# Weights split once in an earlier stage, one-pass sine, FFN norm on ScalarE, bias as a matmul row, X copied by DMA

**Profiler page.** One profiled execution on the slowest core, in us unless ns is written; L12 is line 12 of the kernel. 1 busy time (PEld: TensorE's weight loads), 2 busy tenths in 40 slices (PEclk: granted clock), 3 DMA queues, 4 the chain that ended last, 5 costly groups with the idle time before them and its releaser, 6 DMA issues. The chain is left out here.

```text
span 5129.9 us, 175146 instructions
## 1 busy us (share of the span) xinstructions
PE 4355.0 (85%) x70208; PEld 3374.6 (66%) x70208; DVE 4164.4 (81%) x6496; ACT 3012.5 (59%) x5346; POOL 2948.1 (57%) x1813
## 2 busy tenths in 40 slices
PE   5796899999489888888888887988889889888895
PEld 3564677788267666667666666766666666666674
DVE  5343899997798879889888888989889889888884
ACT  3463333332366667677667666767667667666662
POOL 0001666664576657666666666666666666666661
PEclk9797899999799989999899999999999999999997
DMA  0000000000132322222232222232223232223222
GB/s 20 14 0 22 1 0 0 0 0 1 57 71 53 66 61 60 64 62 53 59 75 60 54 65 60 58 75 53 54 59 73 58 67 54 61 60 66 51 63 59
DMA packets 208041, 241.89 MB, mean 47 GB/s; under 512 B 86286, under 2 KB 109836, under 8 KB 206988
## 3 DMA queue, kind: packets, MB, share of 16 engines
q1 hardware_dynamic: 207372, 231.73, 20.0%
HBM read 26.12 MB, written 4.19 MB: 6 GB/s over the span
## 5 line engine op out<-in xcount | busy, mean ns | idle before, releaser
L2053 POOL TENSOR_TENSOR raw<-raw,rs 128x1024 f32<-128x1024 f32 x384 | 749.8, 1959 | 916.6 <-DVE rs L1868 468.5
L2043 POOL TENSOR_TENSOR spare<-raw,table 128x512 f32<-128x512 f32 x768 | 1023.9, 1361 | 134.4 <-DVE raw L1847 107.9
L1465 PE MATMUL shared<-wqkv_lo,xT_hi 128*128 128x512 f32 x1152 | 569.3, 494 | 151.4 <-DVE xT_lo L1877 80.5
L1840 DVE TENSOR_TENSOR raw<-raw,table 128x1024 f32<-128x1024 f32 x384 | 679.6, 1770 | 13.0 <-POOL spare L2043 7.1
L1689 ACT ACTIVATE raw<-shared 128x512 f32<-128x512 f32 x768 | 463.8, 604 | 239.4 <-PE shared L1467 229.2
L1847 DVE TENSOR_TENSOR raw<-raw,spare 128x1024 f32<-128x1024 f32 x384 | 588.0, 1531 | 13.2
L1520 PE MATMUL trn<-ident,raw 128*128 128x128 f32 x3072 | 494.5, 285 | 106.5 <-POOL raw L2053 75.1
L1520 PEld LDWEIGHTS trn<-ident,raw 128*128 128x128 f32 x3072 | 359.7, 144 | 303.8 <-POOL raw L2053 88.6
L1834 DVE TENSOR_REDUCE ss<-spare 128x16 f32<-128x1024 f32 x384 | 455.1, 1185 | 17.5 <-ACT spare L1694 17.5
L1466 PE MATMUL shared<-wqkv_hi,xT_lo 128*128 128x512 f32 x1152 | 463.6, 402 | 5.1 <-issue 5.0
L1694 ACT ACTIVATE spare<-shared 128x512 f32<-128x512 f32 x768 | 463.9, 604 | 3.1 <-DVE ss L1834 2.9
(11 more groups left out here) (200 smaller groups left out, 9931.8 us busy)
## 6 DMA issues: line engine op xcount, KB each, us to landing
Vw<-V SPq DMA_DIRECT2D x1344, 128.0 KB
Vw<-V SPq DMA_DIRECT2D x192, 64.0 KB
w_ring<-in_L_ffn_Wqkv SPq DMA_DIRECT2D x30, 256.0 KB, 3.0
xs<-X SPq DMA_DIRECT2D x48, 128.0 KB
xs<-X SPq DMA_DIRECT2D x48, 127.0 KB
wo<-in_L_ffn_Wo SPq DMA_DIRECT2D x6, 512.0 KB, 4.1
X<-in_L_attn_x SPq DMA_DIRECT2D x16, 128.0 KB, 2.5
x_before_deep<-X SPq DMA_DIRECT2D x1, 2048.0 KB, 13.7
```

What stands on the lines that cost most here:

```text
L1465: pe.matmul(to, a_hi, b_lo, start=True, stop=False)
L1840: dve.tensor_tensor(x, x, table[:, part, 0, k][:, None, :].to_broadcast([P, H, HD]), ALU.mult).then_inc(cos_part, 1)
L2043: pool.tensor_tensor(dst[:, :, a], src[:, :, 1 - a], table[:, part, 1, k, 32 * a:32 * a + 32][:, None, :].to_broadcast([P, H, 32]), ALU.mu ...
L2053: pool.tensor_tensor(x, x, rs[:, at:at + H][:, :, None].to_broadcast([P, H, HD]), ALU.mult).then_inc(rotated, 1)
```

**Old kernel.**

| what | before |
|---|---|
| median of 3 runs | 5129.57 us (5123.31 to 5130.92) |
| the profiled execution | 5131.73 us, span 5129.9 us |
| TensorE matmul busy | 4355.0 us, 85% |
| VectorE busy | 4164.4 us, 81% |
| ScalarE busy | 3012.5 us, 59% |
| GpSimd busy | 2948.1 us, 57% |
| granted TensorE clock, mean | 0.941 of full speed |
| deep stage, from its first weight load to the end | about 3800 us (1313 to 5130) |

**Reference program.**

```python
x = layernorm(x + linear_attention(x))           # 4 heads of 32
x = layernorm(x + experts(x))                    # top 2 of 8, and a shared expert
x = layernorm(x + feature_attention(x))          # softmax feature maps: softmax(+f), softmax(-f), 16 heads of 64
x = layernorm(x + deep(x))                       # six layers:

def deep(x):
    for i in range(6):
        t = shift_tokens(x)                      # half of the features from the token before
        q, k, v = split(t @ Wqkv[i], 3)          # 128 -> 3 x 1024
        q, k = l2norm(q) * q_scale[i], l2norm(k) * k_scale[i]
        q = q * cos * scale + rotate_half(q) * sin * scale
        k = k * cos / scale + rotate_half(k) * sin / scale
        x = window_attention(q, k, v, 32) @ Wo[i] + x
        t = shift_tokens(x)
        n = (t - mean(t)) / sqrt(var(t) + 1e-5) * ln_g[i] + ln_b[i]
        a, gate = split(n @ W1[i] + b1[i], 2)    # 128 -> 2 x 341
        x = (a * gelu(gate)) @ W2[i] + b2[i] + x
    return x
```

**Change tried.**

- The expert stage now also splits the deep stage's weights: Wqkv and W1 of all six layers come as one array, in 16 units of 1408 columns, each copied by ScalarE (high) and subtracted by GpSimd (low), and stored to two arrays in DRAM. It also makes the six layers' rotary tables on GpSimd and stores them.
- The deep stage fetches ready high and low parts by DMA, issued on GpSimd, straight into the buffers that TensorE reads, chunk by chunk as the old chunk's last use ends. The ring, the splits and the table making are gone from it. Layer 0's Wqkv is fetched in the expert stage.
- The expert stage's and the feature stage's weights are loaded one stage ahead, and the feature stage's folding matmuls move to the start of the expert stage.
- Sine in one pass of 1024 elements; the FFN norm as four ScalarE activations (scale rstd, bias -mean*rstd); b2 as row 85 of the last tile of W2 against a row of ones; the staging copy of X by DMA.

```diff
 # expert stage, ScalarE and GpSimd
+            def split_unit(u, j):
+                act.wait_ge(plain_in[j], 8 * (u - j) + 16)
+                act.wait_ge(split_low, count(u))
+                act.activation(high[:, j], plain[:, j], ACT.Copy).then_inc(split_high, 1)
...
                 for s in range(UN + 3):
+                    if s in (UN // 4, 3 * UN // 4):
+                        j = s // (UN // 2)
+                        split_unit(2 * i + j, j)
...
+                pool.tensor_tensor(low[:, j], plain[:, j], high[:, j].bitcast(F32), ALU.subtract).then_inc(split_low, 1)
+                pool.wait_ge(split_low, count(u + 1))
+                pool.dma_start(split["hi"][:, bass.ds(UNIT * u, UNIT)], high[:, j]).then_inc(high_out[j], 16)
+                pool.dma_start(split["lo"][:, bass.ds(UNIT * u, UNIT)], low[:, j]).then_inc(low_out[j], 16)
...
 # feature stage, SyncE
-            sp.dma_start(wT[:, 0], w["WqT"].rearrange("(r p) d -> p r d", p=P)).then_inc(loaded, 16)
...
-            sp.dma_start(tri[:], c["causal"]).then_inc(loaded, 16)
+            sp.sem_inc(ready, 1)
...
 # deep stage, SyncE: staging of X
+            def bring(q, d):
+                if not (isinstance(q.n, int) and q.n + d == 0):
+                    sp.wait_ge(qk_full, count(QK * (q.n + d - 1) + 1))
+                sp.wait_ge(const_in, 16)
+                sp.dma_start(xs[:], X[:, bass.ds(2 * q.place(d), 2), :]).then_inc(staged, 16)
...
 # deep stage, ScalarE
-            def split_chunk(q, k):
-                l = q.l + 1
-                act.wait_ge(ring_in[k % 2], 16 * (3 * l - 2 + k // 2))
...
-                act.activation(wqkv_hi[:, at:at + 512], w_ring[:, k % 2], ACT.Copy).then_inc(wqkv_high, 1)
...
+                if at == B_NORMAL_STEP:
+                    act.wait_ge(f_shift, count(m + 1))
+                    for k in range(4):
+                        i = act.activation(xn[:, k], xs4[:, k], ACT.Identity, bias=away[:, k:k + 1], scale=rstd[:, k:k + 1])
+                    i.then_inc(f_xn, 1)
...
 # deep stage, VectorE
-                if at == B_NORMAL_STEP:
+                if at == B_AWAY_STEP:
                     dve.wait_ge(f_rstd, count(m + 1))
-                    for k in range(4):
-                        i = dve.tensor_scalar(xn[:, k], xs4[:, k], mv[:, k, 0:1], rstd[:, k:k + 1],
-                                              ALU.subtract, ALU.mult)
-                    i.then_inc(f_xn, 1)
+                    dve.scalar_tensor_tensor(out=away, in0=mv[:, :, 0], scalar=-1.0, in1=rstd,
+                                             op0=ALU.mult, op1=ALU.mult).then_inc(f_shift, 1)
...
 # deep stage, GpSimd
-                for a in range(2):
-                    pool.tensor_tensor(dst[:, :, a], src[:, :, 1 - a],
-                                       table[:, part, 1, k, 32 * a:32 * a + 32][:, None, :].to_broadcast([P, H, 32]),
-                                       ALU.mult).then_inc(sin_part, 1)
+                by = table[:, part, 1, k].rearrange("p (a d) -> p a d", a=2)
+                pool.tensor_tensor(dst, src, by[:, None].to_broadcast([P, H, 2, 32]), ALU.mult).then_inc(sin_part, 1)
...
-            def low_chunk(q, k):
...
+            def load_chunk(l, k):
+
+                last = NSEQ * l - 1
+                part, a = divmod(k, 2)
+                use = PROJ_ORDER.index((1, part, a))
+                if part < 2:
+                    pool.wait_ge(qk_full, count(QK * last + use + 2))
+                else:
+                    pool.wait_ge(v_full, count(VS * last + use - QK + 2))
...
+                pool.dma_start(wqkv_hi[:, cols], split["hi"][:, bass.ds(at, 512)]).then_inc(chunk_in[k], 16)
+                pool.dma_start(wqkv_lo[:, cols], split["lo"][:, bass.ds(at, 512)]).then_inc(chunk_in[k], 16)
...
-                    pool.tensor_tensor(x, x, b2[:, None, :].to_broadcast([P, 4, D]), ALU.add).then_inc(f_bias, 1)
```

More of the change, by code:

```diff
@@ L27 @@
 FH = 341
+LAYER = 3 * INNER + 2 * FH
+UNIT = 1408
 FT = [(0, 128), (128, 128), (256, 85)]
@@ L185, in _ @@
             sp.dma_start(bd[:], c["heads32"]).then_inc(loaded, 16)
+            for to, source in ahead:
+                sp.dma_start(to, source).then_inc(ahead_in, 16)
+            sp.wait_ge(ahead_in, 16 * len(ahead))
         LOADED = 96
@@ L312, in _, with expert_weights, sb, expert_stage @@
                 dve.wait_ge(y_added, count(GS * g + GS))
-def expert_stage(nc, X, c, w):
-    NE = 8
+    nc.clear_and_free_semaphores(counters + [loaded, ahead_in])
+    with nc.Block():
+        pass
+def expert_weights(nc, ctx, c, w, w_next):
+    def sb(name, shape):
+        return ctx.enter_context(nc.sbuf_tensor(name, shape, F32))
+    w13 = sb("e_w13", [P, NE + 1, 2, P])
+    w2 = sb("e_w2", [P, NE + 1, D])
+    gw = sb("e_gw", [P, NE])
+    bias = sb("e_bias", [P, NE])
+    rank = sb("e_rank", [P, NE])
+    wT = sb("e_wT", [P, 2, PAIRS, D])
+    kern = sb("e_kern", [P, 2, PAIRS, HD])
+    loads = [(gw[:], w["gate_w"]), (bias[:], w["expert_bias"].rearrange("(o d) -> o d", o=1).to_broadcast([P, NE])),
+             (rank[:], c["rank8"]), (w13[:, 0:NE, 0], w["w1"]), (w13[:, 0:NE, 1], w["w3"]), (w2[:, 0:NE], w["w2"]),
+             (w13[:, NE, 0], w["sw1"]), (w13[:, NE, 1], w["sw3"]), (w2[:, NE], w["sw2"]),
+             (wT[:, 0], w_next["WqT"].rearrange("(r p) d -> p r d", p=P)),
+             (wT[:, 1], w_next["WkT"].rearrange("(r p) d -> p r d", p=P)),
+             (kern[:, 0], w_next["Kq"].rearrange("(r h) d f -> (h d) r f", h=2)),
+             (kern[:, 1], w_next["Kk"].rearrange("(r h) d f -> (h d) r f", h=2))]
+    return (w13, w2, gw, bias, rank, wT, kern), loads
+def expert_stage(nc, X, c, weights, ahead, wf, source, scales, split, wqkv_hi, wqkv_lo):
     with ExitStack() as ctx:
@@ L392, in _, with load @@
[L392 to L396, removed]
+            def load(u, j):
+                sp.dma_start(plain[:, j], source[:, bass.ds(UNIT * u, UNIT)]).then_inc(plain_in[j], 16)
+            sp.dma_start(rope[:], c["rope"]).then_inc(scales_in, 16)
+            for part in range(2):
+                sp.dma_start(qks[:, part], scales[part].rearrange("(o l) d -> o l d", o=1).to_broadcast([P, DEPTH, HD]))\
+                    .then_inc(scales_in, 16)
@@ new lines, in _ @@
+            for j in range(2):
+                load(j, j)
+            for to, at in ahead:
+                sp.dma_start(to, at).then_inc(ahead_in, 16)
+            sp.wait_ge(roped, count(4 * DEPTH))
+            sp.dma_start(split["table"].rearrange("l p q e k d -> p l (q e k d)"),
+                         ropes[:].rearrange("p l q e k d -> p l (q e k d)")).then_inc(ropes_out, 16)
+            with sp.Fori(0, NI - 1) as i:
+                for j in range(2):
+                    sp.wait_ge(split_low, count(2 * i + j + 1))
+                    sp.wait_ge(scales_in, 48)
+                    load(2 * i + j + 2, j)
@@ L398, in _, with stage, rotary @@
+            for j in range(2):
+                sp.wait_ge(high_out[j], 16 * NI)
+                sp.wait_ge(low_out[j], 16 * NI)
+            sp.wait_ge(first_in, 32)
+            sp.wait_ge(ropes_out, 16)
+            sp.wait_ge(ahead_in, 16 * len(ahead))
         @block.gpsimd
         def _(pool):
-            with pool.Fori(0, 2 * NI) as i:
+            def stage(i):
                 pool.wait_ge(x_turned, count(i))
                 pool.tensor_copy(xs[:], X[:, bass.ds(4 * (i % NI), 4), :]).then_inc(staged, 1)
+            def rotary(l, part):
+                by = qks[:, part, l]
+                pool.tensor_tensor(ropes[:, l, part, 0], rope[:, part, 0], by[:, None].to_broadcast([P, 2, HD]),
+                                   ALU.mult).then_inc(roped, 1)
+                turned = by.rearrange("p (a d) -> p a d", a=2)[:, ::-1][:, None].to_broadcast([P, 2, 2, 32])
+                pool.tensor_tensor(ropes[:, l, part, 1].rearrange("p k (a d) -> p k a d", a=2),
+                                   rope[:, part, 1].rearrange("p k (a d) -> p k a d", a=2), turned,
+                                   ALU.mult).then_inc(roped, 1)
@@ new lines, in low_unit @@
+            def low_unit(i, j):
+                u = 2 * i + j
+                pool.wait_ge(split_high, count(u + 1))
+                if not (isinstance(u, int) and u == 0):
+                    pool.wait_ge(high_out[1 - j], 16 * (i + j))
+                if not (isinstance(u, int) and u < 2):
+                    pool.wait_ge(low_out[j], 16 * i)
+                pool.tensor_tensor(low[:, j], plain[:, j], high[:, j].bitcast(F32), ALU.subtract).then_inc(split_low, 1)
+                pool.wait_ge(split_low, count(u + 1))
+                pool.dma_start(split["hi"][:, bass.ds(UNIT * u, UNIT)], high[:, j]).then_inc(high_out[j], 16)
+                pool.dma_start(split["lo"][:, bass.ds(UNIT * u, UNIT)], low[:, j]).then_inc(low_out[j], 16)
@@ new lines, in _ @@
+            pool.wait_ge(scales_in, 48)
+            for l in range(DEPTH):
+                for part in range(2):
```

(151 more changed lines are left out.)

207 lines of the change are left out of this document (75 added, 132 removed).

**Estimate beforehand.** The deep stage decides, with VectorE and TensorE sharing the limit inside a layer. Gains of 170 (pairs), 50 (layer changes), 25 and 15 (stage starts), less 25 (expert-stage copies), make 235 us: 4895 us, 4805 to 5010 in 8 of 10 cases.

**Effect.** Change in run time: -1.4%.

The changed kernel takes 5054.43 us (5045.35 to 5060.94, 4 runs) against 5126.44 us (5122.81 to 5130.92, 4 runs) of the kernel before on the same chip: a ratio of 0.986, 95% interval 0.984 to 0.987. It is 72 us faster, where 235 us had been forecast, and outside the range of 4805 to 5010 us.

What follows compares the result with a forecast made beforehand.

Steps and rivals of the forecast that it cites:

- That step: Pairs inside a deep-stage layer: VectorE freed of 5 to 6 us, each pair about 3.5 us shorter, 170 us over 48.
- counter-case: Deep-stage pair stays 78 us by TensorE's order; norm passes, fetches hold up ScalarE, GpSimd; expert stage 80 us slower: about 5150 us.
- TensorE's 12 idle us in 85: Inside a layer: TensorE's remaining idle time and its own order let through about 3.5 us of VectorE's saving a pair.
- ScalarE had room for the norm: Deep-stage pairs: ScalarE takes the four norm passes, 4.7 us a pair off VectorE, and has room.
- The relief of GpSimd: Deep-stage pairs: GpSimd does some 8 us less, is not the limit; the 1726 ns cosine pass should shorten a little.
- Layer changes: Five changes between deep-stage layers: ready chunks win back 10 of some 13 us lost at each, 50 us.
- Stage starts: Feature stage's 35.5 us wait goes, folding moves to expert stage: 25 us net; layer 0's split leaves deep stage's start: 15.
- 16 copies of weights on ScalarE: Expert stage: copies of 1408 columns, each perhaps 1.6 us and partly on its chain, cost about 25 us.

**Why the prediction was wrong, and where it was right.**

**The main cause.** The forecast held that VectorE and TensorE share the limit inside a layer, and that 5 to 6 us a pair taken off VectorE would shorten each of 48 pairs by 3.5 us, 170 us in all. That step failed: VectorE's busy time in a middle pair fell from 65.7 to 61.6 us, and the pair went from 75.7 to 76.7. Leaving three of the four norm passes out of the kernel before, with nothing put elsewhere, changed its time by 0.0% (ratio 1.000, 0.999 to 1.001): VectorE's wait for the transposed x rose from 42.5 to 53.7 us in 664 us and took it all up. Adding work to TensorE did cost: 30 more matmuls a pair, 6.9 us by their spacing in its stream, made the middle pairs 6.2 us longer and the kernel 208 us. In the middle of a layer TensorE's in-order stream sets the time as soon as it has more to do, and VectorE's norm passes do not. The forecast's own counter-case had it so, with TensorE's order keeping the pair and the norm passes holding up ScalarE; it came to about 5150 us with 80 us for the expert stage, which lost 23.1, and no gain named at the layer changes, which gave 85.

**How the profile had been misread.** TensorE's 12 idle us in 85 were taken for slack that a lighter VectorE would open. In a middle pair of the kernel before TensorE is busy 67.4 us and idle 8.3. Of these, 3.6 us are ended by nothing that the profile shows, 3.3 of them in one place, once a pair (17.5 us in 664 at the first matmuls of the scores). Only 1.3 are ended by VectorE (12.5 us in 664 at the projection's matmuls), and there VectorE had itself just waited for TensorE's transposes of the same x, which come to it through ScalarE: a round trip, which the length of VectorE's norm passes does not touch. VectorE waited 42.5 us in 664 for what TensorE sends; that row was there to be read.

**Moving the norm cost time.** The forecast said that ScalarE had room for the norm. It had room, but not at that place in its order. VectorE's small product, which the norm needs, is done 3.5 us before the norm starts (the median of 48); in that time ScalarE copies projections and transposed q and k, and in 46 of 48 cases the norm follows a copy of transposed q without idle time between. TensorE waits for it, 11.7 us in 664 where it had waited 0.8. Put back on VectorE alone, in the changed kernel, it gave 0.9% back (a ratio of 0.977 to the kernel before, against 0.986 for the whole change); moved alone, in the kernel before, it cost 0.9% (1.009, 1.007 to 1.011). That is about 47 us, so the rest of the change was worth about 120.

**The relief of GpSimd bought little in the middle pairs.** The forecast gave GpSimd 8 us a pair less and expected the cosine pass to shorten. GpSimd's busy time fell from 49.2 to 42.9 us a pair, and TensorE's wait of 13.5 us in 664 for GpSimd's scaled rows went. With the norm put back on VectorE in the changed kernel the middle pair took 75.8 us; the kernel with three of four norm passes left out, which ran on the same chip and as long as the kernel before, took 76.4, so this was worth about half a microsecond a pair. The cosine pass rose from 1726 to 1918 ns, since the one long sine pass now overlaps it (2830 ns in the 101 of 384 passes that lie mostly beside it); the sum pass behind it, now mostly free of GpSimd, fell from 1556 to 1247 ns. What one-pass sine, staging by DMA and b2 as a row are worth each was not tried.

**Layer changes: right in kind, too small.** 50 us had been forecast for five changes, from ready chunks in place of ring, copy and subtraction: 10 of some 13 us lost at each. The two pairs around a change went from 163.8 to 146.7 us, five times 17.1, or 85 us. The term counted TensorE's idle time in the 30 us with the worst hole and no price for the clock: in the 40 us from 1890 the kernel before is at half clock for about 24 us, the kernel after, in the 30 us from 1880, for about 7. The first pair of a layer took 74.7 us instead of 89.3. No run put the ring back alone, so the cause is read from the traces: those of the four other kernels that keep the ring have 163.6 to 169.3 us around a change, those of the two others without it 145.2 and 146.6.

**Stage starts: right in sum, in part by luck.** The feature stage was to gain 25 us and the deep stage's start 15. Up to the last addition to X in the feature stage it was 22.3, from there to the first `xT_lo` 10.9, 33.2 together. The expert stage was to lose 25 us to 16 copies of weights on ScalarE, and lost 23.1. But the stretch in which the copies stand, from the first to the last addition to X in that stage, grew only from 252.1 to 263.9 us, by 11.8; the copies took 1376 ns each. The stage's first addition to X came 11.3 us later, most of it because TensorE's first transposes of the stage started at 154.9 us instead of 145.0, behind the rotary tables, which GpSimd makes there first and which wait for their scales by DMA. The forecast had no term for those. Two rows of the kernel after: the copies (least, median and most ns, first and last start) and GpSimd's wait for the scales (us in total, times, longest).

```profile
L581 ACT ACTIVATE e_high<-e_plain x16: 1376/1376/1377, 200.0 to 458.6; 128x1408 fp32r<-128x1408 f32 x16
...
POOL e_ropes L466 <- DMA e_qks<-in_L_ffn_k_scale: 17.8, 1, 17.8
```

The sum as it came: 85 us at the layer changes and 10 net at the stage starts, less 25 in the other pairs, 71 in the profiled runs and 72 in the medians. The 25 go with the norm: with it back on VectorE the other 37 pair intervals took 30 us less in all than in the changed kernel.

**What stays open.** TensorE's stream sets the pair when work is added, but taking 30 matmuls a pair out gained nothing: the kernel before went from 5150.69 to 5179.61 us, and the changed kernel took 5100.43 on that chip (5054.43 with all matmuls, in the first comparison), each in one run. In the kernel before, the matmuls that were left took back 2.3 of the 6.9 us at the lower clock, and TensorE's idle time rose by 6.3 us a pair: 2.2 of them ended by nothing that the profile shows, 1.4 by GpSimd's scaled rows, the others by ScalarE and VectorE. So some chain through the other engines binds as soon as TensorE has less to do. Which one, and whether the clock or the waits come first, the runs do not tell. Nor was the norm tried at another place in ScalarE's order.

**What to carry to other kernels.**

Before pricing work off a busy engine, look at what that engine waits for: if it waits in every round for the engine that you believe to be its equal, what you take off it may only become waiting, as it did here. An engine that executes in order has room only where its order has room; a move onto it must be checked at the consumer, by the row of the instruction that needs the result. Holes at the seams between loops can be worth more than percentages inside them, and the half clock around the hole belongs in the price.

**What the runs showed of the hardware.**

- In the kernel before a norm pass takes VectorE about 335 ns alone (333 to 339 in the 16 of 192 passes during which GpSimd ran nothing) and 1260 ns in the mean of the other 176. So most of the 4.7 us a pair that the forecast wanted to save was time that the passes lost beside GpSimd. The Trainium skill, "SBUF — State Buffer", section "Who interferes with whom", says that a `tensor_scalar` whose operands meet certain conditions can take the port pair that VectorE shares with GpSimd, and that whichever engine issues first holds it for its whole instruction; the trace agrees in that the passes are longer beside GpSimd, by those two numbers.
- Cosine and sum passes are longer beside GpSimd too: 1218 and 1225 ns alone, 1938 and 1942 ns in the mean with GpSimd beside them (kernel before).
- Taking matmuls out lowered TensorE's granted clock: 0.97 with three passes, 0.92 with two, over the same 664 us; on one chip, over the whole kernel, 0.934 to 0.941 in 13 runs with three and 0.910 in the run with two.
